# Two batches of softmax attention joined into one pipe of units on one Trainium2 core

### What does this kernel compute?

```python
x = x + _L0_xattn_ref(_layernorm(x), ctx, ctx, ctx)      # 8192 context rows per batch, gelu
x = x + _L0_attn_ref(_layernorm(x), ...)
x = x + _L0_ffn_ref(_layernorm(x), ...)                  # router, top 2 of 8 experts
...
def _L0_attn_ref(x, Wq, Wkv, Wo, norm_w, norm_b, out_norm_w, out_norm_b):
    xn = layer_norm(x, norm_w, norm_b)
    q = xn @ Wq
    kv = xn @ Wkv
    k, v = (kv[..., :DIM_HEAD], kv[..., DIM_HEAD:])
    q = q.reshape(b, n, HEADS, DIM_HEAD).transpose(0, 2, 1, 3) * SCALE
    sim = jnp.einsum('bhid,bjd->bhij', q, k)
    attn = jax.nn.softmax(sim, axis=-1)
    out = jnp.einsum('bhij,bjd->bhid', attn, v)
    out = out.transpose(0, 2, 1, 3).reshape(b, n, INNER) @ Wo
    return layer_norm(out, out_norm_w, out_norm_b)
```

### Which lines change?

One loop over 64 units plus one drain takes the place of two loops with a drain each. k and v have tiles for both batches; batch 0's head outputs go into the unused columns of xT and no longer into q_o. Batch 1's k, its four q products and its v turn stand at fixed units from 26 to 39, batch 0's output projection at 43, 46, 49 and 52, its final turns at 55 to 61, all through PSUM bank 7. Batch 0's output norm takes its variance from a square with a running sum on ScalarE, as batch 1's already did, in place of a copy and VectorE's statistics. The ring of probability tiles has four slots for five. Some steps of batch 1's norm move by a few units.

```diff
-    SLOTS = 5
+    SLOTS = 4
...
-        K_BANK, V_BANK = (bank[0], bank[7]), (bank[1], bank[6])
-        Q_BANK = ((bank[2], bank[4], bank[5], bank[7]), (bank[7], bank[4], bank[5], bank[7]))
-        NORM_BANKS = ((bank[7], bank[7], bank[7], bank[6]), (bank[2], bank[3], bank[4], bank[2]))
-        Y_OF = (bank[2:4] + bank[0:2], (bank[0], bank[1], bank[6], bank[4]))
+        K_BANK, V_BANK = (bank[0], bank[7]), (bank[1], bank[7])
+        Q_BANK = ((bank[2], bank[4], bank[5], bank[7]), (bank[7],) * 4)
+        ASIDE = (bank[7],)
+        Y_OF = ((bank[7],) * 4, (bank[0], bank[1], bank[6], bank[4]))
...
-        kT_hi, kT_lo = split_sb(b_, "kT", [P, S])
+        kT0_hi, kT0_lo = split_sb(b_, "kT0", [P, S])
+        kT1_hi, kT1_lo = split_sb(b_, "kT1", [P, S])
+        kT_hi, kT_lo = (kT0_hi[:], kT1_hi[:]), (kT0_lo[:], kT1_lo[:])
         vT = activated[:, 0, :]
-        vp_hi, vp_lo = split_sb(b_, "vp", [P, TB, 3, DH])
+        vp_hi, vp_lo = split_sb(b_, "vp", [P, B * TB, 3, DH])
...
-        PIPE = UNITS + OUT_LAG
-        def pair_out(u):
-            w = u - OUT_LAG + 1
+        ALL = B * UNITS
+        PIPE = ALL + OUT_LAG
+        def pair_out(v):
+            w = v - OUT_LAG + 1
             return w // (2 * TB) if w >= 0 and w % (2 * TB) == 2 * TB - 1 else None
...
-        ADD_AT, B_STAT_AT, B_SCALE_AT = 0, 4, 10
-        Y_SHIFT_AT, C_STAT_AT, C_NORM_AT = 3, 14, 33
-        X_BIAS_AT = 20
-        TURN_AT, TURN_EVERY = (22, 36), (3, 1)
-        Q_AT = {1: 2, 2: 7, 3: 18}
-        KV_AT = 35
-        RW_AT = 1
+        def oT(n):
+            b, p = n // PAIRS, n % PAIRS
+            return (xT_hi[:, p, 0:S], xT_lo[:, p, 0:S]) if b == 0 else (q_o[:, p, 0, :], q_o[:, p, 1, :])
+        ADD_AT, B_STAT_AT, B_SCALE_AT, B_TURN_AT = 0, 8, 14, 18
+        Q_AT = ({1: 2, 2: 7, 3: 11}, {0: 28, 1: 33, 2: 36, 3: 39})
+        KV_AT, V_TURN_AT, X_BIAS_AT, RW_AT = 26, 31, 24, 34
+        Y_AT, C_STAT_AT, Z_TURN_AT, C_NORM_AT = 43, 51, 55, 64
         LOGIT_AT = PIPE - 2
...
-            for b in range(B):
-                for u in range(UNITS):
-                    v = UNITS * b + u
...
-                    for n, at in ((("b", B_STAT_AT + TB),), (("y", 0), ("c", C_STAT_AT + 3 * TB - 2)))[b]:
-                        if u == at:
-                            power(n, 1 - b)
-                    t = tile_at(u, B_SCALE_AT + 2, 1)
-                    if t is not None and b == 0:
-                        b_bias(t)
-                    t = tile_at(u, Y_SHIFT_AT + 1, 3)
-                    if t is not None and b == 1:
-                        y_weight(t)
-                    t = tile_at(u, Y_SHIFT_AT + 2, 3)
-                    if t is not None and b == 1:
-                        y_add(t)
-                    t = tile_at(u, X_BIAS_AT, 2)
-                    if t is not None and b == 1:
-                        x_bias(TB + t)
+            for v in range(ALL):
+                pool.wait_ge(inv_done, v + 1)
+                p = prob[:, v % SLOTS, :]
+                nc.gpsimd.tensor_tensor(p, p, row_inv[:, v:v + 1].broadcast_to([P, S]), ALU.mult).then_inc(prob_done, 1)
+                if v == B_STAT_AT + TB:
+                    power("b", 1)
+                t = tile_at(v, B_SCALE_AT + 2, 1)
+                if t is not None:
+                    b_bias(t)
+                t = tile_at(v, X_BIAS_AT, 2)
+                if t is not None:
+                    x_bias(TB + t)
+                t = tile_at(v, Y_AT + 3, 3)
+                if t is not None:
+                    power("y", t)
+                t = tile_at(v, Y_AT + 6, 3)
+                if t is not None:
+                    y_add(t)
+            power("c", 0)
...
-            def y_copy():
-                for t in range(TB):
-                    act.wait_ge(y_done, t + 1)
-                    nc.scalar.activation(y_sb[:, t, :], Y_OF[0][t][:, :], ACT.Copy).then_inc(y_copied, 1)
-            def normalised(n, i, tile, src, done):
-                act.wait_ge(norm_shift[n], 1)
-                nc.scalar.activation(tile, src, ACT.Identity, bias=shift[n][:, i % TB:i % TB + 1],
-                                     scale=rstd[n][:, i:i + 1]).then_inc(done, 1)
+            def y_scale(t):
+                act.wait_ge(norm_rstd["y"], t + 1)
+                act.wait_ge(y_scaled, t + 1)
+                nc.scalar.activation(y_sb[:, t, :], y_sb[:, t, :], ACT.Copy, scale=rstd["y"][:, t:t + 1]).then_inc(y_weighted, 1)
+            def y_square(t):
+                act.wait_ge(y_done, t + 1)
+                if t >= 1:
+                    act.wait_ge(y_squared, t)
+                nc.scalar.activation(y_sb[:, t, :] if t < TB else hid[:, 0, :], Y_OF[t // TB][t % TB][:, :], ACT.Square,
+                                     scale=float(D) ** -0.5, accum_out=y_var[:, t:t + 1]).then_inc(y_squared, 1)
...
+                t = tile_at(v, Y_AT + 1, 3)
+                if t is not None:
+                    y_square(t)
+                t = tile_at(v, Y_AT + 5, 3)
+                if t is not None:
+                    y_scale(t)
...
-            def c_behind(u):
-                if u == Y_SHIFT_AT:
-                    shift_tiles("y", 0)
-                t = tile_at(u, C_STAT_AT, 3)
+            def y_eps(t):
+                dve.wait_ge(y_squared, t + 1)
+                V.tensor_scalar_add(var_eps["y"][:, t:t + 1], y_var[:, t:t + 1], EPS).then_inc(norm_var["y"], 1)
+            def c_behind(v):
+                t = tile_at(v, Y_AT + 2, 3)
+                if t is not None:
+                    y_eps(t)
+                    V.tensor_tensor(y_sb[:, t, :], Y_OF[0][t][:, :], ow_row[:], ALU.mult).then_inc(y_scaled, 1)
+                t = tile_at(v, C_STAT_AT, 3)
                 if t is not None:
                     dve.wait_ge(self_added, t + 1)
                     stat_tile("c", x_res[:, t, :], t)
-                if u == C_STAT_AT + 3 * TB - 2:
+                if v == C_STAT_AT + 3 * TB - 2:
                     stat_end("c", 0)
-                t = tile_at(u, C_NORM_AT, 1)
+                t = tile_at(v, C_NORM_AT, 1)
                 if t is not None:
                     if t == 0:
                         dve.wait_ge(norm_rstd["c"], 1)
                         dve.wait_ge(xn_turned["b"], NT)
                     norm_tile("c", t, xn_ready["c"])
-            for b in range(B):
...
-                if b == 1:
-                    q_lo(1, 0)
-                    for t in range(TB):
-                        dve.wait_ge(y_copied, t + 1)
-                        stat_tile("y", y_sb[:, t, :], t)
-                    stat_end("y", 0)
-                for u in range(PIPE):
-                    v = UNITS * b + u
...
-                    (b_behind, c_behind)[b](u)
-                    for r in range(2):
-                        for p in q_at(u - 1 - r):
-                            q_lo(b, p, (r,))
-                    t = tile_at(u, TURN_AT[b] + 1, TURN_EVERY[b])
...
-                    if b == 0 and u == KV_AT:
-                        k_lo(1)
-                    if b == 1 and u == RW_AT:
-                        dve.wait_ge(rw_hi_done, 1)
-                        V.tensor_tensor(rw[:, :, 1, :], rw_raw[:], f32(rw[:, :, 0, :]), ALU.subtract).then_inc(rw_lo_done, 1)
-                if b == 0:
+            for v in range(PIPE):
+                if v < ALL:
...
+                b_behind(v)
+                c_behind(v)
+                for r in range(2):
+                    for b, p in q_at(v - 1 - r):
+                        q_lo(b, p, (r,))
+                t = tile_at(v, B_TURN_AT + 1, 2)
+                if t is not None:
+                    xT_lo_tile("b", TB + t, ASIDE)
+                t = tile_at(v, Z_TURN_AT + 1, 2)
+                if t is not None:
+                    xT_lo_tile("c", t, ASIDE)
+                n = pair_out(v - 1)
+                if n is not None:
+                    dve.wait_ge(oT_hi_done, n + 1)
+                    V.tensor_tensor(oT(n)[1], HEAD_OUT[n % 2][:, :], f32(oT(n)[0]), ALU.subtract).then_inc(oT_lo_done, 1)
+                if v == KV_AT + 1:
+                    k_lo(1)
+                if v == V_TURN_AT + 1:
                     v_lo(1)
+                if v == RW_AT + 1:
+                    dve.wait_ge(rw_hi_done, 1)
+                    V.tensor_tensor(rw[:, :, 1, :], rw_raw[:], f32(rw[:, :, 0, :]), ALU.subtract).then_inc(rw_lo_done, 1)
...
-                elif p == 0:
-                    pe.wait_ge(proj_lo_done, LOS + split_to(-1))
-                elif p == PAIRS - 1:
-                    pe.wait_ge(proj_lo_done, LOS + split_to(0))
+                elif p == 1:
+                    pe.wait_ge(v_lo_done, 2)
+                else:
+                    pe.wait_ge(proj_lo_done, LOS + split_to(p - 1))
...
-            def y_begin():
-                pe.wait_ge(oT_lo_done, PAIRS - 1)
-                for t in range(TB):
-                    last = product(Y_OF[0][t][:, :],
```

(332 more changed lines are left out.)

74 lines of the change are left out of this document (2 added, 72 removed).

### What did one profiled run look like?

How to read it: one execution, slowest core, us unless ns; L and a number is a source line. 1 busy time by engine, 2 the same in 40 slices (tenths; PEclk the granted TensorE clock), 3 DMA queues, 4 the chain that set the end, 5 groups by cost and what they waited for, 6 DMA issues and landing times.

```text
span 1351.9 us, 18180 instructions
## 1 busy us (share of the span) xinstructions
PE 1315.1 (97%) x6075; PEld 1083.0 (80%) x6075; DVE 870.2 (64%) x1174; ACT 682.5 (50%) x943; POOL 398.8 (30%) x338
## 2 busy tenths in 40 slices
PE   6999999999999999999999898999999999999997
PEld 5888888888888888888886676787888888888886
DVE  5644444444485444444445857877999999999994
ACT  3333333333344333333335757752878877877874
POOL 2222222222255222222223626727322222112211
PEclk9999999999999999999999999998999999999999
DMA  7223222222222222222210000323435841466300
GB/s 257 94 104 106 101 93 93 93 93 93 94 94 94 94 102 106 101 93 93 93 63 0 1 1 0 133 87 133 133 100 189 304 150 27 150 217 216 91 9 1
DMA packets 51065, 138.39 MB, mean 102 GB/s; under 512 B 5440, under 2 KB 5952, under 8 KB 51008
## 3 DMA queue, kind: packets, MB, share of 16 engines
q1 hardware_dynamic: 45776, 127.17, 26.1%
q0 software_dynamic: 5232, 10.50, 3.8%
HBM read 223.63 MB, written 10.22 MB: 173 GB/s over the span
## 4 chain that ended last, share of the span: by engine, by line
PE 91%; DVE 5%; ACT 2%; issue 1%; DMA 0%; POOLq 0%; SPq 0%; ACTq 0%
PE bank L1381 28%; PE bank L1383 28%; PE bank L1382 28%; PE bank L1389 4%; DVE activated L1155 1%; DVE probT_lo L1162 1%; PE bank L1541 1%; PE bank L1613 1%; ACT prob L806 1%; PE bank L1542 1%; DVE q_o L1099 0%; ACT probT_hi L800 0%; DVE gu_lo L1082 0%; DMA x_res<-in_x 0%; PE bank L1643 0%
## 5 line engine op out<-in xcount | busy, mean ns | idle before, releaser
L475 POOL TENSOR_TENSOR ctxN_lo<-ctxN_raw,ctxN_hi 128x512 fp32r<-128x512 f32 x128 | 165.3, 1291 | 505.3 <-DVE ctxN_hi L984 505.3
L990 DVE TENSOR_TENSOR hid<-bank,activated 128x512 f32<-128x512 f32 x128 | 88.4, 691 | 277.8 <-ACT activated L683 277.8
L683 ACT ACTIVATE activated<-bank 128x512 f32<-128x512 f32 x128 | 76.6, 598 | 361.3 <-PE bank L1383 361.3
L1381 PE MATMUL bank<-xT_hi,ctxT_lo 128*128 128x512 f32 x512 | 200.5, 392 | 2.1 <-DVE ctxT_lo L977 2.1
L1382 PE MATMUL bank<-xT_lo,ctxT_hi 128*128 128x512 f32 x512 | 199.8, 390 | 0.0
L1383 PE MATMUL bank<-xT_hi,ctxT_hi 128*128 128x512 f32 x512 | 199.7, 390 | 0.0
L1381 PE MATMUL bank<-ctxN_hi,hidT_lo 128*128 128x512 f32 x512 | 199.4, 389 | 0.1
L1383 PE MATMUL bank<-ctxN_hi,hidT_hi 128*128 128x512 f32 x512 | 199.2, 389 | 0.0
L1382 PE MATMUL bank<-ctxN_lo,hidT_hi 128*128 128x512 f32 x512 | 199.2, 389 | 0.0
L1082 DVE TENSOR_TENSOR gu_lo<-raw,gu_hi 128x2048 fp32r<-128x2048 f32 x69 | 156.4, 2292 | 10.1 <-ACT gu_hi L743 4.9
L1381 PE MATMUL bank<-gu_hi,xT_lo 128*128 128x512 f32 x376 | 149.0, 396 | 1.3 <-issue 0.5
(11 more groups left out here) (237 smaller groups left out, 2408.6 us busy)
## 6 DMA issues: line engine op xcount, KB each, us to landing
raw<-in_gate_up SPq DMA_DIRECT2D x69, 1024.0 KB
ctxT_raw<-in_ctx_turned SPq DMA_DIRECT2D x64, 512.0 KB, 3.7
ctxN_raw<-in_ctx_rows SPq DMA_DIRECT2D x64, 512.0 KB, 4.6
wo_raw<-in_gate_up SPq DMA_DIRECT2D x23, 1024.0 KB
xn<-in_down SPq DMA_DIRECT2D x23, 1024.0 KB
x_res<-in_down SPq DMA_DIRECT2D x23, 1024.0 KB
out_x<-x_res SPq DMA_DIRECT2D x8, 256.0 KB, 2.5
xn_rows<-xn SPq DMA_DIRECT2D x8, 256.0 KB, 2.3
```

What stands on the lines that cost most here:

```text
L475: nc.gpsimd.tensor_tensor(ctxN_lo[:, k % 2, :], ctxN_raw[:, (k // 2) % 2, k % 2, :], f32(ctxN_hi[:, k % 2, :]), ALU.subtract).then_inc(ctx ...
L683: nc.scalar.activation(activated[:, k % 2, :], X1[k % 2][:, :], ACT.Gelu_apprx_tanh).then_inc(gelu_done, 1)
L990: V.tensor_tensor(hid[:, k % 2, :], X1[k % 2][:, :], activated[:, k % 2, :], ALU.mult).then_inc(hid_done, 1)
L1381: nc.tensor.matmul(out_ap, l_lo, r_hi, start=start and i == 0, stop=False)
```

### What were the times without the change?

| | before |
|---|---|
| median of 3 runs | 1350.6 us |
| profiled execution | 1353.64 us, span 1351.9 us |
| PE / DVE / ACT / POOL busy, share of the span | 97% / 64% / 50% / 30% |
| first and last score matmul (L1541) | 722.8 us, 874.9 us |
| chain that ended last, by engine | PE 91%, DVE 5%, ACT 2%, issue 1% |

### What was expected?

TensorE was taken to set the pace, though not full everywhere. Units 26 to 63 save 9.2 us, the tail about 2 more, a scale may hold VectorE 1.5: net 9.7 us, to 1341 us, range 1333 to 1349.

### Faster or slower?

Run time went up by 4.4%.

The changed kernel took 1411.69 us (median of 4 runs, 1410.19 to 1412.86) against 1352.21 us for the kernel before: a ratio of 1.0438, 95% interval 1.0416 to 1.0461. It is slower by 59.5 us.

The account below looks back on a forecast made before the run.

Parts of the forecast that it names:

- the price of an inserted product: Units 26 to 63: k and four q products cost 60 matmuls, 13.0 us; the output projection 48 matmuls, 10.4 us.
- The sum: From unit 26 to the last score: 67.3 + 13.0 + 10.4 + 2.3 - 4.2 = 88.8 us for 98, 9.2 saved.
- half of the units' idle time: In the units, inserted products fill half of TensorE's idle 0.22 us per unit, taking 4.2 us off.
- The other side: Strongest case against: units' rhythm breaks, nine inserted products cost 15 us above their matmuls, 1356 us; chance of slower 0.08.
- the serial reuse of bank 7: At the nine inserted products, one PSUM bank used in turn helps break the units' rhythm; each costs 1.7 us extra.
- The squares and scalings added on ScalarE: In the units, this added ScalarE work helps break their rhythm, within the 15 us case ending at 1356 us.
- the 1.55 us estimated: TensorE's need for one unit: five 512-column matmuls of about 0.217 us plus four turns taken as 0.45 us.
- The stretch between the batches: Between batch 0's and batch 1's scores TensorE is nearly full, 121 instructions in 26 us; hardly any work is removed.
- five probability slots to four: In the units, one probability slot fewer costs nothing, as ScalarE already waits for the same turn before its exponent.
- the 1.5 us forecast: In the drain, batch 0's normalising scale, computed behind GpSimd's last unit, may hold VectorE for 1.5 us.
- The tail was to lose about 2 us: After the last score, batch 0's final turns leave the tail, giving about 2 us more.
- TensorE's work in the refill: From 816 to 830 us, about 54 x 0.19 = 10.5 us of TensorE work in 14 us; drain and refill are removed.

### Why was the prediction wrong?

The prediction was 1341 us, from 1333 to 1349, and 0.08 for slower; measured were 1411.7 us against 1352.2.

**Main cause.** In the joined pipe 18 products and turns stand between units, all through one PSUM bank (7), each behind a wait for a result of VectorE's (once GpSimd's). For 16 of them that result comes only behind VectorE's split of the probability turn that TensorE issued just ahead. TensorE kept to the order of its program, so it stood 18 times, 47.8 us in sum, with ScalarE and VectorE idle while it then did the product. Behind these stands its granted clock fell ten times from 2.4 to 1.2 GHz between 740 and 940 us. With those 18 issued one step later in TensorE's order and nothing else changed the kernel took 1359.2 us, 52.5 us less. With the stands kept but filled by idle matmuls, which held the clock, it took 1390.8 us: so 20.9 us are the clock's, and the other 31.6 of the 52.5, by difference, the standing itself.

**The step that failed: the price of an inserted product.** The sum took k, q and the projection at their matmuls' time, and even let them fill half of the units' idle time, 88.8 us for units 26 to 63 in place of 98. From the start of unit 26 to the last score the kernel after took 140.5 us, with 14 of the stands, 36.5 us, in it. What was not asked is how far back, in each engine's own order, the awaited result lies. The code shows it (a step is one pass of an engine's loop over the units): VectorE reads bank 7 in its step v - 1 and TensorE uses it next in its step v, but ahead of that read VectorE's step v - 1 splits a turn that TensorE issues in its step v. One step in the numbers is no distance at all. The kernel before had the right distance: there three of the norm's turns went through bank 7 every third step, two steps behind VectorE's read, and two of them stood 0.44 and 0.65 us for it. The change put the turns every second step, one step behind, and the three that wait for this read stood 2.1 to 2.2 us.

**The other side was named too small.** The prediction saw the serial reuse of bank 7 as the danger, at 1.7 us for each of nine products, 15 us. There were 18 insertions, as the turns wait too, at 47.8/18 = 2.7 us; and the low clock, another 20.9 us, was not in it. The squares and scalings added on ScalarE, which it named too, are still there in the run of 1359.2 us.

**Bank 7 brings the wait, the order made it long.** The three q products that stood between batch 1's units before, spread over three banks, did not wait at all. But with the same single bank as after the change and one step more of distance, the stands shrink from 47.8 to 12.6 us. The Trainium skill, page "Perfetto Trace Analysis", section "Optimization Strategy", says that the same gap repeating on the engine that should be full can mean too little SBUF or PSUM for the next tile. Here the gap repeated 18 times, and the run with the same bank, but later issue, says that the order of issue was most of it.

**What held.** A unit by itself takes 1.6 us where nothing holds it (scores at 857.00, 858.60 and 860.22 us after the change), near the 1.55 us estimated. The stretch between the batches held hardly any idle TensorE time (25.0 of 26 us busy before), and TensorE's stands from unit 18 to the last score sum to 8.7 us before, so there was little to win: with the insertions one step later, the 64 units take 157.0 us, still more than the 152.1 of two separate pipes, and two steps bring 158.0. Going from five probability slots to four made no wait of its own that the trace shows. VectorE was held 1.2 us in the tail for GpSimd's scale, near the 1.5 us forecast.

**What else missed.** The tail was to lose about 2 us by the turns that left it, but it stayed as it was: 477.0 us from the last score to the end before, 477.6 after. A slip enters no sum: TensorE's work in the refill, taken as 54 x 0.19, is 10.3 us and not 10.5.

**What stays open.** With the 18 insertions one or two steps later the kernel is still 0.5% slower than before. With one step 12.6 us of stands at the insertions remain, and 2.6 us ahead of batch 1's first scores are new; with two steps they turn into waits for exponents and q. Which of them the 0.5% is, no run shows. Whether another spacing would make the joined pipe faster than two pipes wasn't tried.

### What carries over to other kernels?

When work is inserted into a software pipe, write down for every wait which instruction of the other engine ends it, what that engine does ahead of it in the same step, and which instruction of the waiting engine feeds that: if it is the one just issued, the engines take turns instead of overlapping, and the insertion costs the whole round trip (here 1.7 to 4.3 us, for a turn that takes TensorE 0.35 us). Stretches with every engine less busy than before and many equal idle times before the inserted instructions are the sign of it. On TensorE the stands cost twice, since the work behind them may run at half clock; filling them with idle matmuls prices that part.

### What did the runs show of the hardware?

A stand of about 2.1 us was followed by the lower clock in one place (stand until 789.64 us, clock 0.50 from 790 to 792 us) and not in another (stand until 783.71 us, clock 1.00 from 784 to 786 us), in the same kernel. At 1.2 GHz the start-to-start time of a 512-column matmul was 0.43 us (808.60, 809.03, 809.45 us in the timeline after), at 2.4 GHz 0.23 us (740.12 and 740.35 us). TensorE was busy for only 148.7 of the 200 us from 740 to 940 us after the change, and the low clock still cost 20.9 us: filling the stands with idle matmuls gave that back. That the products slowed by it were those for which the other engines waited is the likely reason; no run shows it by itself.
